# Attention steps in another order, a causal mask in quadrants, later weight preparation, and routing one-hots in 16 bits

## What was changed

Five things. The causal mask, added by a matmul with an identity, goes as four 64x64 tiles instead of two of 128x128, from a mask that is kept in two variants. Within a step, calls are put in another order on all engines: the score turns of the second half move into the next step, and the turned attention rows and the early logits go to another bank. The folding of the weights (`setup`) is called within the first step that has an embedding. The preparation of the first expert's weights moves from tails 4 to 7 to later places on ScalarE (tails 5 to 7) and GpSimd (tail 7), with the measuring of the second expert moved as well. In the routing, one-hots are made from bfloat16 numbers with the column index innermost, VectorE does the weighing that GpSimd did, and the table holds place, start of the sequence and parity, so that a token number is one addition.

```diff
 # TensorE: mask, and the order of a step
             def scores(at, two):
-                for q in (2 * two, 2 * two + 1):
-                    eng.matmul(S[q % 2][:, :], identb[:, :], causal[:, :], start=True, stop=False, skip_group_check=True)
+                for c in range(2):
+                    for r in range(2):
+                        rows, half = slice(r * HP, (r + 1) * HP), slice(c * HP, (c + 1) * HP)
+                        eng.matmul(S[r][half, :], identb[rows, rows], causal[rows, r ^ c, :], start=True, stop=False,
+                                   skip_group_check=True)
...
             def step(ahead, early, front, mid, back, chosen, past, tail):
                 if mid is not None:
                     scores(mid, 0)
                 if back is not None:
-                    weigh_values(back, 1)
+                    probs_turn(back, 2)
+                    probs_turn(back, 3)
+                if mid is not None:
...
+                    eng.matmul(VB[:, 0:D], y_t[0:ZN, :], zv_s[:, :], start=True, stop=True).then_inc(v_ps, 1)
+                if back is not None:
+                    weigh_values(back, 0)
                 if chosen is not None:
...
                     mm.then_inc(o_ps, 1)
...
                     eng.transpose(FB[:, P:2 * P], pair_emb[:, early.u, :], ident[:, :]).then_inc(embT_ps, 1)
                 if mid is not None:
+                    scores(mid, 1)
+                if back is not None:
+                    weigh_values(back, 1)
+                if mid is not None:
+                    probs_turn(mid, 0)
                     probs_turn(mid, 1)
...
                     mm.then_inc(qk_ps, 1)
...
                 if back is not None:
+                    eng.wait_ge(av_sb, back.i + 1)
+                    for g in range(QUARTERS):
+                        mm = eng.transpose(AV[:, g * P:(g + 1) * P], av_row[:, g * P:(g + 1) * P], ident[:, :])
+                    mm.then_inc(row_ps, 1)
                 if early is not None:
...
                     eng.matmul(VB[:, D:2 * D], emb_t[:, :], proj_s[:, :], start=True, stop=True).then_inc(h_ps, 1)
+                    if isinstance(early.i, int) and early.i == 0:
+                        setup()
...
+                if back is not None:
+                    eng.wait_ge(attn_sb, back.i + 1)
+                    turn(AV, attn, attnT_ps)
...
+                    eng.matmul(AV[:, D:WIDE], emb_t[:, :], proj_r[:, :], start=True, stop=True).then_inc(lg_ps, 1)
 # ScalarE: weight preparation
-                if tail in (4, 5, 6):
-                    if tail == 4:
-                        eng.wait_ge(order_sb, 1)
-                        early_expert.append(expert_at(eng, 0))
-                    for n in (2 * tail - 8, 2 * tail - 7):
-                        scale_piece(0, early_expert[0], n)
-                    for n in (2 * tail - 8, 2 * tail - 7):
+                if tail == 5:
+                    first_part(0, early_expert[0], 0)
+                    scale_piece(0, early_expert[0], 1)
+                    first_part(0, early_expert[0], 1)
+                if tail == 6:
+                    scale_piece(0, early_expert[0], 2)
+                    first_part(0, early_expert[0], 2)
+                if tail == 7:
+                    for n in range(3, PIECES):
+                        scale_piece(0, early_expert[0], n)
                         first_part(0, early_expert[0], n)
 # GpSimd: the weights' second halves, and the weighing of the one-hots
-                if tail is not None and tail >= 5:
...
-                    for n in range(2 * (tail - 5), 2 * (tail - 5) + 2):
+                if tail == 7:
+                    eng.wait_ge(order_sb, 1)
+                    early_expert.append(expert_at(eng, 0))
+                    for n in range(PIECES):
                         second_weights(0, early_expert[0], n)
...
-            def weigh(g, u):
-                waits_apart(eng, (hashed, 5), (oh_hi, g + 1), (tab_mm, g - 1))
...
-                eng.tensor_tensor(hv[:, :, 1, :], hi,
-                                  iota_pair[:, bass.ds(g * GROUP, GROUP)].unsqueeze(2).to_broadcast([P, GROUP, TILES]),
-                                  ALU.mult).then_inc(oh_hc, 1)
 # VectorE: one-hots and token numbers
             def onehots(g, u):
                 wait(eng, tab_mm, g - 1)
-                eng.tensor_tensor(onehot_hi[:, u, 0:GROUP * TILES].rearrange("p (c t) -> p c t", c=GROUP),
-                                  iota_tile[:, :].unsqueeze(1).to_broadcast([P, GROUP, TILES]),
-                                  hi.unsqueeze(2).to_broadcast([P, GROUP, TILES]), ALU.is_equal).then_inc(oh_hi, 1)
-                eng.tensor_tensor(onehot_lo[:, u, :].rearrange("p (c t) -> p c t", c=GROUP),
-                                  iota_lo[:, :].unsqueeze(1).to_broadcast([P, GROUP, P]),
-                                  lo.unsqueeze(2).to_broadcast([P, GROUP, P]), ALU.is_equal).then_inc(oh_lo, 1)
+                eng.tensor_tensor(onehot_hv[u][:, 2, :, :], iota_lo[:, 0:TILES, :], hi.unsqueeze(1).to_broadcast([P, TILES, GROUP]),
+                                  ALU.is_equal).then_inc(oh_hi, 1)
+                eng.tensor_tensor(onehot_lo[u], iota_lo[:, :, :], lo.unsqueeze(1).to_broadcast([P, P, GROUP]),
+                                  ALU.is_equal).then_inc(oh_lo, 1)
+                eng.wait_ge(oh_hi, g + 1)
+                eng.tensor_tensor(onehot_hv[u][:, 1, :, :], onehot_hv[u][:, 2, :, :],
+                                  seq_start[:, bass.ds(g * GROUP, GROUP)].unsqueeze(1).to_broadcast([P, TILES, GROUP]),
+                                  ALU.mult).then_inc(oh_hc, 1)
...
-            done(eng.tensor_copy(pair_i, pair))
-            done(eng.tensor_scalar(half_i, pair_i, 1, None, ALU.arith_shift_right))
-            done(eng.tensor_copy(half_f, half_i))
+            place, start_of, odd = (bank[4][:, v * TILES:(v + 1) * TILES] for v in range(3))
             done(eng.tensor_scalar(place_f, place, -1.0, 0.0, ALU.add, ALU.max))
...
             for u in range(2):
-                eng.tensor_copy(tok_idx[:, u:u + 1], tok_of[:, u:u + 1]).then_inc(tidx, 1)
+                eng.tensor_tensor(tok_idx[:, u:u + 1], start_of[:, u:u + 1], place_f[:, u:u + 1], ALU.add).then_inc(tidx, 1)
+            eng.tensor_tensor(tok_of[:, :], start_of, place_f, ALU.add).then_inc(tok_sb, 1)
```

More of the change, by code:

```diff
@@ L278, in build @@
         pos_f, pos_i = part(PAIRS), part(PAIRS, dt=I32)
[L279 to L282, removed]
+        hi_i = part(PAIRS, dt=I32)
+        hi_b, lo_b = part(PAIRS, dt=BF16), part(PAIRS, dt=BF16)
+        onehot_lo = [part(P, GROUP, dt=BF16) for _ in range(2)]
+        onehot_hv = [part(3, TILES, GROUP, dt=BF16) for _ in range(2)]
         chosen_mask = sb("chosen_mask", [P, SEQS, 2, EXPERTS])
@@ L656, in _ @@
         def _(eng):
-            eng.wait_ge(const_q, 5)
+            eng.wait_ge(const_q, 7)
             eng.wait_ge(const_v, N_CONST)
[L659 to L667, removed]
@@ L693, in _, with setup @@
-            mm.then_inc(r_fold, 1)
-            eng.wait_ge(r_put, 2)
+            eng.wait_ge(ld_proj, 32)
+            def setup():
+                for c in range(KC):
+                    eng.wait_ge(p_mid, 1)
+                    mm = eng.transpose(AV[:, c * RANK:(c + 1) * RANK], centred[:, c * P:(c + 1) * P], ident[0:RANK, 0:RANK])
+                mm.then_inc(p_turned, 1)
+                eng.wait_ge(ld_att, N_ATT)
+                eng.wait_ge(r_mean, 1)
+                for c in range(KC):
+                    mm = eng.matmul(PT[0][:, 0:EXPERTS], mean_of, rw_s[:, c, 0:EXPERTS], start=(c == 0), stop=(c == KC - 1))
+                mm.then_inc(r_mean_ps, 1)
+                for m in range(KC):
+                    for c in range(KC):
+                        mm = eng.transpose(S[0][:, (m * KC + c) * P:(m * KC + c + 1) * P], wo_s[:, c, m * P:(m + 1) * P], ident[:, :])
+                mm.then_inc(r_turned, 1)
+                for m in range(KC):
+                    mm = eng.transpose(S[1][:, m * P:(m + 1) * P], proj_s[:, m * P:(m + 1) * P], ident[:, :])
+                mm.then_inc(r_turned, 1)
+                eng.wait_ge(p_scaled, 2 * KC)
+                for c in range(KC):
+                    mm = eng.matmul(FB[0:ZN, :], centred_t[:, c, :], wqk_s[:, c, :], start=(c == 0), stop=(c == KC - 1))
+                mm.then_inc(fold_ps, 1)
+                for c in range(KC):
+                    mm = eng.matmul(OB[0:ZN, 0:D], centred_t[:, c, :], wv_s[:, c, :], start=(c == 0), stop=(c == KC - 1))
+                mm.then_inc(fold_ps, 1)
+                eng.wait_ge(r_flat, 2)
+                eng.wait_ge(r_centred, 1)
+                for n in range(KC + 1):
+                    for m in range(KC):
+                        turned_w = wo_t[:, m, n * P:(n + 1) * P] if n < KC else proj_t[:, m, :]
+                        mm = eng.matmul(PT[1][:, n * EXPERTS:(n + 1) * EXPERTS], turned_w, centred_r[:, m, :], start=(m == 0),
```

(76 more changed lines are left out.)

292 lines of the change are left out of this document (105 added, 187 removed).

## What the kernel has to compute

```python
h = 0.5 * (weight[(31*x + 7) % 16384] @ proj + weight[(131*x + 13) % 16384] @ proj)
y = layernorm(layernorm(h), ln_w, ln_b)
q, k, v = y @ wq, y @ wk, y @ wv                 # 16 heads of 16
a = softmax(q @ k.T / 4 + causal) @ v
h = h + layernorm(h) + a @ wo
n = layernorm(h)
p = softmax(n @ router_w.T); w, e = top_k(p, 2)
for each token t and each of its two experts e:
    h[t] += w[t, e] * (silu(n[t] @ gate_w[e].T) * (n[t] @ up_w[e].T)) @ down_w[e].T
```

## The kernel as it stood

| | |
|---|---|
| time, median of three runs | 890.93 us |
| profiled execution | 890.64 us, span 888.9 us |
| TensorE (PE) busy | 786.0 us, 88% |
| VectorE (DVE) busy | 654.1 us, 74% |
| ScalarE (ACT) busy | 552.8 us, 62% |
| GpSimd (POOL) busy | 484.4 us, 54% |
| 200 to 300 us (attention): PE, DVE, ACT, POOL busy | 95.25, 81.93, 68.53, 53.05 us |
| 405 to 420 us (end of attention): PE, DVE, ACT, POOL busy | 0.85, 8.59, 6.80, 11.08 us |
| 420 to 440 us (routing): PE, DVE, ACT, POOL busy | 6.63, 19.83, 5.44, 12.31 us |
| 500 to 600 us (experts): PE, DVE, ACT, POOL busy | 97.57, 83.48, 75.81, 71.07 us |

### Profiler output for the unedited kernel

One profiled execution on the slowest core, in us unless ns is written; L12 is line 12 of the kernel. 1 busy time (PEld: TensorE's weight loads), 2 busy tenths in 40 slices (PEclk: granted clock), 3 DMA queues, 4 the chain that ended last, 5 costly groups with the idle time before them and its releaser, 6 DMA issues. The chain is left out here.

```text
span 888.9 us, 29899 instructions
## 1 busy us (share of the span) xinstructions
PE 786.0 (88%) x9293; PEld 659.0 (74%) x9294; DVE 654.1 (74%) x1877; ACT 552.8 (62%) x1328; POOL 484.4 (54%) x672
## 2 busy tenths in 40 slices
PE   3799999999999999851359999999999999999995
PEld 2566666666666676640259989999899999999994
DVE  2358888888888888966968878889787766666663
ACT  1256666666666666643257877778778655555552
POOL 3335555555555555315637767767677745554443
PEclk9599999999999999975579999999999999999998
DMA  6304884111111110000002332322322333222332
GB/s 177 101 14 117 230 234 130 30 30 30 30 30 30 30 35 27 26 24 30 1 22 41 51 47 38 47 41 41 47 39 46 50 51 47 43 42 45 47 48 24
DMA packets 48932, 49.14 MB, mean 55 GB/s; under 512 B 14736, under 2 KB 43408, under 8 KB 48880
## 3 DMA queue, kind: packets, MB, share of 16 engines
q0 software_dynamic: 15680, 20.80, 15.1%
q1 hardware_dynamic: 33200, 27.69, 10.8%
HBM read 30.60 MB, written 17.86 MB: 55 GB/s over the span
## 5 line engine op out<-in xcount | busy, mean ns | idle before, releaser
L875 PE MATMUL bank<-region,gu_all 128*128 128x128 f16 x4686 | 277.6, 219 | 5.8 <-DVE region L1457 3.2
L875 PEld LDWEIGHTS bank<-region,gu_all 128*128 x4686 | 268.1, 97 | 13.3 <-issue 9.4
L627 POOL DMA_INDIRECT out_hidden<-region,row_idx x71 | 119.3, 1681 | 76.0 <-DVE region L1487 45.3
L899 PE MATMUL bank<-down_all,region 128*128 x1207 | 144.0, 273 | 3.5 <-DVE region L1469 2.6
L1457 DVE SCALAR_TENSOR_TENSOR region<-bank,tile_gain,region 128x384 f32<-128x384 f32 x142 | 86.5, 615 | 64.0 <-ACT region L1105 49.6
L899 PEld LDWEIGHTS bank<-down_all,region 128*128 128x128 f16 x1207 | 115.2, 98 | 17.1 <-issue 4.7
L1102 ACT ACTIVATE region<-bank,tile_gain 128x384 f32<-128x384 f32 (+1 forms) x142 | 74.6, 525 | 79.5 <-PE bank L875 75.4
L947 ACT ACTIVATE region<-bank,region 128x128 f32<-128x128 f32 x256 | 73.2, 369 | 58.1 <-DVE region L1184 58.1
L1184 DVE TENSOR_REDUCE region<-bank 128x4 f32<-128x512 f32 x128 | 82.4, 685 | 35.7 <-PE bank L707 35.6
L616 POOL DMA_INDIRECT region<-normed_tokens,tok_idx x71 | 71.1, 1001 | 59.2 <-DVE tok_idx L1482 18.9
L717 PE MATMUL bank<-ident,region 128*128 128x128 f32 x512 | 75.8, 283 | 23.9 <-ACT region L947 23.9
(11 more groups left out here) (226 smaller groups left out, 1449.7 us busy)
## 6 DMA issues: line engine op xcount, KB each, us to landing
gu_all<-in_gate_up SPq DMA_DIRECT2D x16, 352.0 KB
normed_tokens<-x_row SPq DMA_DIRECT2D x32, 129.0 KB, 2.4
gu_all<-in_gate_up SPq DMA_DIRECT2D x16, 256.0 KB
down_all<-in_down SPq DMA_DIRECT2D x8, 512.0 KB
out_hidden<-hidden SPq DMA_DIRECT2D x32, 128.0 KB, 2.3
region<-normed_tokens,tok_idx POOLq DMA_INDIRECT x71, 2.9
out_hidden<-region,row_idx POOLq DMA_INDIRECT x71
region<-in_emb,gathered_idx POOLq DMA_INDIRECT x64, 2.6
```

The costliest lines, as they stand in the source:

```text
L627: eng.indirect_dma_start(out=out, out_offset=bass.IndirectOffsetOnAxis(ap=row_idx[:, at.u:at.u + 1], axis=0), in_=y_s[:, at.u, :], in_offs ...
L875: mm = eng.matmul(out, parts[c][w_part], xe_t[:, at.u, (x_part * KC + c) * P:(x_part * KC + c + 1) * P], start=(c == 0 and x_part + w_part ...
L899: mm = eng.matmul(bank[6][:, 0:D], h_part[:, half, c * P:(c + 1) * P], parts[c][w_part], start=(half == 0 and c == 0 and h_part is h_hi an ...
```

## On the chip

Slower: a run takes 1.4% more time than it did.

The changed kernel took 901.76 us (median of four runs, 901.48 to 903.91) against 889.79 us for the kernel before on the same chip: a ratio of 1.0135, 95% interval 1.0096 to 1.0175. It is slower by 1.4%, where 859 us was forecast. The profiled execution took 901.91 us, its span 899.7 us.

A forecast was written before the change was run, and what follows sets the result against it. The prediction took TensorE to bound the attention stage. Gains of 12 (attention steps), 9 (drain), 9 (routing) and 3 (start) less 1 (collision) gave 32 us, so 859 us, range 838 to 881.

The forecast's parts named there:

- Little from the order: Attention step: the new call order gains little, fewer waits for the softmax but a new wait for the normalised rows.
- TensorE for the bound in the attention: Attention stage: a step is about 11.1 us, TensorE is busy 95% of it, and the rest is waiting.
- Forecast for the attention steps: Attention stage: 0.4 us a step from overlapping mask quadrants, over some 28 steps 12 us less.
- The mask term: Attention mask matmuls, 1.2 us a step: four independent tiles can overlap, saving 0.4 us a step.
- The strongest way to slower: Attention mask: quadrants run one after another, adding 1.2 us a step, about 909 us in all; chance of slower overall 0.11.
- The drain's size: Drain after the attention steps: late preparation takes weight scaling and casts out of it, 9 us less.
- The collision of the late halves: Routing: late GpSimd halves may now collide with it and give back 1 us.
- The routing loop's mechanism: Routing: without GpSimd's weighing and with 16-bit operands a round takes some 1.6 us, 8 us less; shorter conversion 1 us.
- The start: Kernel start: the first wait for the normalised embedding, 2.36 us, hides behind the folding; 3 us with its chain.

## Review

### Why the prediction was wrong

The main cause of the slower kernel is one block in GpSimd's step. The change put the two 16-bit halves of the normalised tokens, 1.18 us, ahead of the copy into `base`, and on ScalarE it put the value rows behind the new base, which waits for that copy; the diff printed ahead leaves out both. Together they closed a ring through GpSimd, ScalarE, TensorE and VectorE of 11.64 us, the measured step, where the steps before averaged 11.04 us. Swapping only the halves and the copy back on GpSimd took the changed kernel from 901.76 to 879.90 us, from 1.0135 to 0.9892 of the kernel before, with the two intervals apart. The 22 steps in the middle of the attention stage fell with it from 259.3 to 239.5 us, against 243.0 us in the kernel before.

ScalarE's new base, 200 to 300 us, in the kernel before and in the changed kernel (busy us, mean ns of one | idle before):

```profile
L1032 ACT ACTIVATE new_base<-bank,region 128x256 f32<-128x256 f32 x9 | 5.1, 564 | 5.4 <-POOL base L562 5.4
...
L1011 ACT ACTIVATE new_base<-bank,region 128x256 f32<-128x256 f32 x9 | 5.1, 564 | 16.0 <-POOL base L574 16.0
```

- **"Little from the order" was the step that failed.** The prediction took TensorE for the bound in the attention, 95% busy, and looked for new waits in TensorE's and VectorE's calls. It found one (TensorE's for the normalised rows, which came, at 0.38 us a step) and never followed GpSimd's order. Forecast for the attention steps -12 us, measured +23.0 us. The profile of before had the hint: ScalarE's new base already waited for the base copy, 5.4 us in nine steps from 200 to 300 us, where it is 16.0 us in the changed kernel. So whatever is put ahead of that copy may be passed on. In the old order the value rows stood ahead of that wait on ScalarE; the change turned this round as well. With the value rows put back ahead of the new base, and nothing else, the kernel took 888.94 us, and the step became 11.16 us, shorter by the 0.49 us that this arm of the ring lost.
- **The mask term was right in size and worth little.** Four quadrants take 0.41 us instead of 0.59 us, 0.36 us a step where 0.4 was forecast (28 steps of 0.4 us are 11.2 us; the prediction wrote 12). But the ring sets the step, not TensorE: with the full mask back the step stayed at 11.65 us. The strongest way to slower that the prediction named, quadrants that run one after another, did not happen.
- **The clock adds to the loss.** The granted clock from 110 to 340 us went from 1.00 to 0.96, and a step after one with a fall took about 12.32 us instead of 11.65 us. Five such steps lie among the 22 in the middle, so an estimate from these rows is 3.4 of the 16.3 us lost there. With the GpSimd swap the clock is 1.00 again; with the full mask alone it is 0.99 and the time 898.65 us, so whether the quadrants cost any time through the clock is not clear of the noise, and what makes the clock fall in one step and not in the next is not shown.
- **The drain's size was right in part by luck: 9 us forecast, 11.6 measured.** Late preparation was to bring all of it and brought 4.2 us: with the preparation put back the drain was still 24.5 us, against 31.9 us before and 20.3 us in the changed kernel. The other 7.4 us came with the rest of the change, for which the prediction had no term.
- **The collision of the late halves was sized at 1 us, and the index arithmetic became 7.2 us longer.** 5.0 us of that are late preparation: with it put back the chain took 8.7 us instead of 13.7 us. For most of its length this dependent chain of short operations on VectorE runs beside GpSimd's second halves of 1.5 us each. Five operations between SBUF tiles took 1.25 to 2.15 us there; one that reads PSUM took 0.15 us, and a reduction, with one SBUF input, took 0.22 us. With the halves back at their old place the first of the five took 0.17 us. The Trainium skill's page "SBUF — State Buffer" (section "SBUF: two separate sides") calls the port that VectorE and GpSimd share an exclusive lock, which the one that starts first holds for its whole instruction; the trace agrees, as an operation on eight numbers is stretched to about one GpSimd operation. Late preparation as a whole came out even: 900.93 us without it, 901.76 us with it.
- **The routing loop's mechanism was right and its bound was not.** 9 us were forecast for loop and conversion, 2.3 us measured. VectorE's comparison fell from 1.68 to 0.45 us, and its own part of a round to 2.56 - 1.13 = 1.43 us, below the 1.6 us forecast for the round (eight rounds of 2.74 less 1.6 us would have been 9 us, where the prediction wrote 8), but the term left TensorE at its old price. TensorE's matmuls went from 1.11/8 = 0.14 us to 0.32 us each, and a round came to 2.56 us, against 2.74 us before. The main part of that is the layout, in which both operands are read 16 bytes apart: laid out flat, and with the same columns as in the change, the matmuls took 0.17 us at the same clock, while VectorE's writes then took 4.89 instead of 0.68 us.
- **The start gained more than forecast in its own stretch**, 5.6 instead of 3 us, by the same mechanism: the folding now runs beside the first embedding's statistics. But the first three steps behind it took 3.1 us longer in the same trace.
- **What stays open:** with the swap on GpSimd the ring still runs through GpSimd's power, at 10.8 to 11.0 us. With halves and routing weights both moved out of its way the kernel took 887.11 us (890.08 us for the kernel before on that chip), and the shorter of its two steps, 10.79 us, is TensorE's 8.55 us without idle time from a mask to the turns of the value rows, and 2.24 us from there through VectorE's division to the next mask. No run came near the forecast 0.4 us a step below 11.04 us; the best steady pair of steps averaged 10.88 us. Whether the new order can do better, with both orders put right together or the division earlier, was not run, and the 3.6 us that the last six steps lost are not explained.

### What to carry to other kernels

When the order of a software pipeline changes, write down one ring per engine: from a buffer's copy through each engine's program back to the next such copy, with the durations of the rows; the step is at least the longest ring, and an engine that is busy half the time can close it (GpSimd here, 5.81 of 11.64 us). A wait of half a microsecond that is harmless today (here ScalarE's for GpSimd's base copy) marks a place to check before work is moved ahead of it: 1.18 us put there cost 0.6 us a step. A faster operand layout for the writer has to be priced on the reader too, before the loop is called shorter.

### What the runs showed of the hardware that was not expected

- VectorE writing 16-bit results 256 bytes apart: 1,024 elements took 4.89 us, against 0.68 us for the same operation with results side by side, seven times as long. ScalarE's operation on 568 elements, reading and writing them 426 bytes apart, went from 0.77 to 2.73 us.
- TensorE reading 16-bit operands 16 bytes apart took 0.32 us a matmul against 0.17 us flat, both at 1.2 GHz (granted clock 0.50). The Trainium skill's page "SBUF — State Buffer" (section "Door 1: The DMA port swizzle") speaks of 16-byte lines and a penalty for each access that goes to a new one; the two layouts agree with it in direction, and no run here separates it from other causes.
- Four 64x64 tiles of 512 columns took 0.41 us together where two 128x128 matmuls of 512 columns took 0.59 us: tiles that share rows or columns of the array do overlap.
